# Attention kernel on eight cores: the low part of the exponentials computed in four operations, and the row maxima transposed before they are split

## The chip, the cores and the metric

The kernel runs on the 8 cores of one Trainium2 chip. Each core has TensorE (PE, with its weight loads shown as PEld), VectorE (DVE), ScalarE (ACT), GpSimd (POOL) and SyncE (SP, which here only issues DMAs). Every core holds all the weights and works on 4 of the 32 batches; nothing passes between cores. The metric is the time of one execution on the device in microseconds (us), of the slowest core.

## The reference, cut to what matters

A gated block on x (32 batches of 128 tokens, 256 features), with a context of the same shape:

```
h  = layernorm(x)
h1 = LN1(h  + MHA_A(h, h, h, mask_s))              # 16 heads of 16 features
h2 = LN2(h1 + MHA_B(h1, ctx, ctx, mask per batch))
h3 = LN3(h2 + relu(h2 @ ff_w1 + ff_b1) @ ff_w2 + ff_b2)
x1 = x + tanh(g_xattn) * h3
out = x1 + tanh(g_ffn) * bitlinear_ffn(layernorm(x1))   # ternary weights, 8-bit activations
MHA: w = softmax(where(mask == 0, -1e9, q k^T / 4)); out = (w v) @ wo + bo
```

## The kernel before, in words

Each core's 4 batches form two groups (g = 0 and 1, written "0:" and "1:" in the orders) of two batches (b = 0, 1). The work is cut into steps named by stage and part: Ap and Bp are the projections ahead of the two attentions, A and B the attentions, C the feed-forward, E the quantised feed-forward. Each engine runs its steps in an order written out by hand (ORDER), strictly one behind the other; semaphores join the engines. So a step that waits holds up all that stands behind it on its engine.

For one attention (A or B), one group and one batch b, the steps that the change touches are these.

- smax, four quarters of four heads: PE computes the masked scores with queries on the partitions (L786 or L789 for the mask, L793 for the products) into one of two PSUM banks, and DVE takes the negative maximum over the keys (L1152), so that after the fourth quarter nm[s] holds 128 queries x 16 heads in 32 bits.
- Splitting and M: right behind the fourth reduction DVE copies nm to bf16 (L1160, the high part), and subtracts that from nm (L1162, the low part), both into nm2, 16 columns each. PE transposes nm2 (L803, bf16, 128 x 128) into a PSUM bank. ACT copies it to mT (L997). DVE has no step M.
- scores, two halves of 8 heads: PE computes the scores again with keys on the partitions (L816 mask in stage A, L821 products), and adds the maxima by multiplying mT with a selector of heads, head_row (L823). Its first half waits until mT is there (read of step M). ACT takes the exponential twice, in 32 bits to e32 (L990, two buffers) and in 16 bits to ehi (L992, four buffers). POOL computes elo = e32 - ehi in one operation of 1024 columns (L1386).
- values, two halves: PE waits for the whole elo of that half and then runs, for each of 8 heads, three small products (L838 and L839 with ehi, L841 with elo). DVE then divides (L1171, L1173) and the steps O, W and N follow: transpose of the heads' outputs (L851, copy L577), output projection (L687, sum L1183), layer norm (L1112 to L1122 on DVE, a power on POOL at L1377 that writes lrs, L1191 and L1199 on DVE).

ACT waits, ahead of the exponential to e32, until the elo two halves earlier is done, as e32 has two buffers. Between its elo steps POOL's queue holds the powers (lrs) and, once a group, two additions of 128 x 256 (L1406). Setup work is mixed into DVE's order: set.gate scales LN3's weights by tanh (L1090, L1091), set.clip rounds the ternary weights (L1100, L1101), set.mean works on their means (L1094), 1:Ap.V writes the low part of V (L1130).

The pieces of the orders that the prediction speaks of, before the change:

```
PE:  0:A.scores.0.1 0:A.M.1 1:A.smax.0.0 1:A.smax.0.1 0:A.scores.1.0 1:A.smax.0.2
DVE: 0:A.smax.1.2 0:A.smax.1.3 1:A.smax.0.0 1:A.smax.0.1 0:set.mean.0 1:Ap.V 1:A.smax.0.2
PE:  1:A.smax.1.3 1:A.M.1 1:A.scores.1.0 0:set.mean.2 1:A.values.0.1 1:A.scores.1.1
DVE: 1:A.smax.1.3 1:Bp.K 0:Bp.Q 0:set.mean.2 1:A.values.0.1
ACT: 1:A.scores.0.1 1:A.M.1 0:set.scale.1 1:A.scores.1.0
```

Of the kernel before, what the change touches and what calls it, by code (L numbers as in the profile page):

```python
# [66 lines left out]
def evacuates(step):  # L67
# [7 lines left out]
    if step[0:2] == ("C", "F"):  # L75
# [81 lines left out]
        1:A.O.0 0:B.smax.0.2 0:B.smax.0.3 1:A.W.0 1:A.values.1.1 0:B.smax.1.0 1:A.N.0 1:A.O.1 1:A.W.1
        0:B.smax.1.1 1:A.N.1 0:set.clip.1 1:Bp.Q 0:B.values.0.1 0:B.smax.1.2 0:B.smax.1.3 0:B.O.0
        0:set.clip.2 0:B.W.0 0:B.N.0 0:set.scales 1:B.smax.0.0 1:B.smax.0.1 1:B.smax.0.2 1:B.smax.0.3
        1:B.smax.1.0 1:B.smax.1.1 0:B.values.1.1 0:C.F.0.1 1:B.smax.1.2 0:B.O.1 1:B.smax.1.3 0:B.W.1  # L160
        0:B.N.1 0:C.F2.0 0:C.stats.0 1:B.values.0.1 1:B.O.0 0:C.apply.0 0:E.norm.0 0:E.quant.0 1:B.W.0
        0:C.F.1.1 1:B.N.0 0:E.GU.0.0 0:C.F2.1 0:E.GU.0.1 0:C.stats.1 0:E.R.0 0:E.GU.0.2 0:E.GU.0.3
        1:B.values.1.1 0:C.apply.1 1:B.O.1 0:E.norm.1 1:C.F.0.1 0:E.quant.1 0:E.Q2.0 1:B.W.1 1:C.F2.0
        1:B.N.1 1:C.stats.0 0:E.GU.1.0 1:C.apply.0 0:E.GU.1.1 1:E.norm.0 1:E.quant.0 0:E.GU.1.2
        1:C.F.1.1 0:E.GU.1.3 0:E.R.1 0:E.DN.0.2 1:E.GU.0.0 0:E.Q2.1 1:C.F2.1 1:C.stats.1 1:E.GU.0.1
        1:C.apply.1 1:E.GU.0.2 1:E.norm.1 1:E.GU.0.3 1:E.quant.1 1:E.R.0 1:E.Q2.0 0:E.DN.1.2 1:E.GU.1.0
# [1287 lines left out]
```

## Time and profile before

| what | value |
|---|---|
| median of 3 runs | 192.51 us (191.36 to 192.84) |
| the profiled execution's own time | 192.83 us |
| its span on the slowest core (core 7), first to last instruction | 191.0 us |
| spans of the eight cores | 185.4 to 191.0 us |
| busy on core 7: PE, PEld, DVE, ACT, POOL | 148.2, 115.7, 127.2, 83.1, 59.6 us |
| mean granted TensorE clock of the cores | 0.926 to 0.982 |

The span is that of one core; the time has 1.8 us around it. Busy time of PE is the sum of pipelined matmuls, so that it counts more than the array works. Idle time of an engine costs something only where the others wait for it.

### The profile page before, as it was taken

How to read it: one execution, taken by the hardware profiler on the slowest of the kernel's cores; microseconds unless marked ns; L12 is line 12 of the kernel's file. 1: busy time of each engine (PE TensorE's matmuls, PEld its weight loads, DVE VectorE, ACT ScalarE, POOL GpSimd, SP SyncE). 2: the span in 40 equal slices, each digit the busy share in tenths (PEclk: the TensorE clock that was granted, in tenths of full speed). 3: DMA queues.
4: the chain of work that ended last, by engine and by line, in shares of the span. 5: the costliest groups of instructions: out<-in, count | busy, mean ns of one | idle time of the engine just before them, and what ended most of it. 6: DMA issues, size and time to landing. Idle time of an engine off the chain costs nothing.

```text
span 191.0 us, 3581 instructions; the slowest of 8 cores (185.4 to 191.0 us)
## 1 busy us (share of the span) xinstructions
PE 148.2 (78%) x1362; PEld 115.7 (61%) x1362; DVE 127.2 (67%) x322; ACT 83.1 (43%) x117; POOL 59.6 (31%) x63
## 2 busy tenths in 40 slices
PE   0027998687797876798883979999999999964882
PEld 0015876455585754676662759988969859732461
DVE  0381247886795688339566872688979979879841
ACT  2042226305457945842291172535432363262661
POOL 7495000000756510573551144451451121011000
PEclk9999999979999999669699699999999999999558
DMA  4855694938709501479105100000000000000001
GB/s 126 202 199 160 225 122 50 145 74 175 265 3 137 197 0 40 101 254 211 60 2 91 22 0 5 0 3 0 0 0 3 0 3 0 29 0 3 27 2 53
DMA packets 8025, 14.29 MB, mean 75 GB/s; under 512 B 1456, under 2 KB 6214, under 8 KB 7369
## 3 DMA queue, kind: packets, MB, share of 16 engines
q1 hardware_dynamic: 7398, 13.92, 31.2%
q10 hardware_dynamic: 611, 0.15, 0.6%
q8 instruction: 11, 0.18, 0.4%
q14 instruction: 5, 0.04, 0.1%
HBM read 9.34 MB, written 0.54 MB: 52 GB/s over the span
## 4 chain that ended last, share of the span: by engine, by line
PE 43%; DVE 16%; issue 15%; POOL 10%; ACT 8%; DMA 6%; SPq 1%; POOLq 0%; DVEq 0%; ACTq 0%
PE lin_C L687 10%; POOL elo L1386 7%; PE lin_B L687 7%; PE lin_A L687 4%; DMA late<-in_pairs 3%; DMA stk_K<-qk_AK 3%; ACT ehi L992 2%; PE lin_C L897 2%; PE lin_B L676 2%; POOL lrs L1377 2%; DVE nm_A L1152 2%; ACT e L990 2%; PE smax L793 2%; DVE h L1199 1%; PE st L823 1%
## 5 line engine op out<-in xcount | busy, mean ns | idle before, releaser
L1386 POOL TENSOR_TENSOR elo<-e,ehi 128x1024 f16<-128x1024 f32 x16 | 35.0, 2185 | 55.5 <-ACT ehi L992 55.5
L1377 POOL TENSOR_TENSOR lrs<-lve,neghalf 128x1 f32<-128x1 f32 (+1 forms) x18 | 10.9, 606 | 54.3 <-DVE lve L1122 54.3
L821 PE MATMUL st<-stk_Q,stk_K 128*128 128x128 f16 x128 | 18.6, 231 | 0.0
L1152 DVE TENSOR_REDUCE nm_B<-smax 128x4 f32<-128x512 f32 x16 | 10.7, 685 | 7.7 <-PE smax L793 7.6
L990 ACT ACTIVATE e<-st,xcol 128x1024 f32<-128x1024 f32 x8 | 8.9, 1116 | 15.8 <-PE st L823 15.8
L793 PEld LDWEIGHTS smax<-stk_K,stk_Q 128*128 128x128 f16 x128 | 10.6, 104 | 5.1 <-issue 1.7
L821 PEld LDWEIGHTS st<-stk_Q,stk_K 128*128 128x128 f16 x128 | 13.4, 104 | 0.2
L793 PE MATMUL smax<-stk_K,stk_Q 128*128 128x128 f16 x128 | 13.2, 228 | 0.0
L1152 DVE TENSOR_REDUCE nm_A<-smax 128x4 f32<-128x512 f32 x16 | 10.5, 685 | 3.5 <-PE smax L793 3.4
L990 ACT ACTIVATE e<-st 128x1024 f32<-128x1024 f32 x8 | 8.2, 1022 | 8.4 <-PE st L823 8.4
L838 PE MATMUL av<-vhi_all,ehi 128*128 128x17 f16 x128 | 11.0, 171 | 0.7 <-POOL elo L1386 0.6
L838 PEld LDWEIGHTS av<-vhi_all,ehi 128*128 128x128 f16 x128 | 10.2, 96 | 1.6 <-POOL elo L1386 1.1
L841 PE MATMUL av<-vhi_all,elo 128*128 128x17 f16 x128 | 11.0, 171 | 0.0
L729 PE MATMUL lin_C<-ident,h 128*128 128x128 f32 x8 | 1.7, 350 | 11.1 <-DVE h L1309 11.1
L841 PEld LDWEIGHTS av<-vhi_all,elo 128*128 128x128 f16 x128 | 10.0, 96 | 0.0
L823 PE MATMUL st<-mT_A,head_row 128*128 128x128 bf16 x64 | 9.8, 233 | 0.0
L687 PE MATMUL lin_B<-hT_C,w 128*128 128x128 f32 x64 | 9.3, 288 | 0.0
L816 PE MATMUL st<-mask_add,ident_huge 128*128 128x512 bf16 x16 | 6.6, 411 | 3.2 <-ACT ehi L992 2.8
L992 ACT ACTIVATE ehi<-st,xcol 128x1024 f16<-128x1024 f32 x8 | 8.9, 1108 | 0.0
L823 PE MATMUL st<-mT_B,head_row 128*128 128x128 bf16 x64 | 8.7, 229 | 0.0
L786 PE MATMUL smax<-mask_add,ident_huge 128*128 128x512 bf16 x16 | 6.5, 409 | 2.8 <-DVE nm_A L1152 1.7
L687 PEld LDWEIGHTS lin_B<-hT_C,w 128*128 128x128 f32 x64 | 8.4, 192 | 0.3
(263 smaller groups left out, 421.4 us busy)
## 6 DMA issues: line engine op xcount, KB each, us to landing
w<-in_ff_w SPq DMA_DIRECT2D x2, 1024.0 KB, 6.2
late<-in_pairs SPq DMA_DIRECT2D x2, 512.0 KB, 7.8
late<-in_w_gate SPq DMA_DIRECT2D x1, 1024.0 KB, 7.0
stk_Q<-qk_AQ SPq DMA_DIRECT2D x8, 128.0 KB, 4.1
stk_K<-qk_AK SPq DMA_DIRECT2D x8, 128.0 KB, 4.8
late<-in_w_up SPq DMA_DIRECT2D x1, 1024.0 KB, 8.5
stk_K<-qk_BK SPq DMA_DIRECT2D x8, 128.0 KB, 4.3
late<-in_w_down SPq DMA_DIRECT2D x1, 1024.0 KB, 6.6
```

Source lines behind the costliest of these rows:

```text
L687: mm = eng.matmul(dst, lhs(k), rhs(k), start=(start and k == 0), stop=(end and k == n_k - 1))
L793: mm = eng.matmul(bank[:, i * P:(i + 1) * P], stk[g, "Q"][:, h, tok], stk[g, "K"][:, h, tok], start=False, stop=True, skip_group_check=True)
L816: eng.matmul(st[:, k2 * 512:(k2 + 1) * 512], ident_huge[:, :], mbT.unsqueeze(1).to_broadcast([P, 4, P]), start=True, stop=True)
L821: eng.matmul(dst, stk[st_.g, "K"][:, h, tok], stk[st_.g, "Q"][:, h, tok], start=(s == "B"), stop=False, skip_group_check=True)
L823: mm = eng.matmul(dst, head_row[:, h, :], mT[s][:, b, :], start=False, stop=True, skip_group_check=True)
L838: eng.matmul(dst, high_e, vhi[s][st_.g][:, b, h, :], start=True, stop=False, skip_group_check=True)
L841: mm = eng.matmul(dst, low_e, vhi[s][st_.g][:, b, h, :], start=False, stop=True, skip_group_check=True)
L990: eng.activation(e32[:, (n - 1) % 2, :], st[:, :], ACT.Exp, scale=SCORE, bias=mask)
L992: eng.activation(ehi[:, (n - 1) % NE, :], st[:, :], ACT.Exp, scale=SCORE, bias=mask).then_inc(st_drained, 1)
L1152: eng.tensor_reduce(nm[s][:, b, 4 * part:4 * part + 4], smax[(turn - 1) % 2][:, :].rearrange("p (h k) -> p h k", h=4), AX_X, ALU.max, nega ...
L1377: eng.tensor_tensor(lrs[n][:, a:b], lve[n][:, a:b], neghalf[:, 0:b - a], ALU.pow).then_inc(ln_rstd[n], 1)
L1386: eng.tensor_tensor(elo[:, (k - 1) % NE, :], e32[:, (k - 1) % 2, :], ehi[:, (k - 1) % NE, :], ALU.subtract).then_inc(elo_ready, 1)
```

## The change

The step orders of PE, ACT, POOL and SP stay as they are. In DVE's order eight steps M are put in, one for each stage, group and batch. The maxima stay in 32 bits through the transpose: PE transposes nm itself (128 x 16, 32 bits) once the fourth reduction is done, ACT copies the 16 x 128 result to rows 0 to 15 of mT in bf16 (the high part), and DVE's new step M subtracts these rows from the PSUM bank and writes the low part into rows 32 to 47 of mT. Only then is the bank counted as drained, and with it mT as ready. The two DVE operations on 128 x 16 are gone. Separately, POOL computes elo in four operations of 256 columns, each with its own signal, and PE waits in the step values ahead of every second head for the quarter that it needs.

```diff
@@ order of DVE (cut)
-        0:A.smax.0.0 0:A.smax.0.1 1:Ap.K 0:A.smax.0.2 0:Bp.K 0:A.smax.0.3 0:A.smax.1.0 0:A.smax.1.1
-        0:set.bv.1 0:set.zero.3 0:A.smax.1.2 0:A.smax.1.3 1:A.smax.0.0 1:A.smax.0.1 0:set.mean.0 1:Ap.V
-        1:A.smax.0.2 1:A.smax.0.3 0:set.gate 0:A.values.0.1 1:A.smax.1.0 1:Bp.V 0:A.O.0 0:A.W.0
...
+        0:A.smax.0.0 0:A.smax.0.1 1:Ap.K 0:A.smax.0.2 0:Bp.K 0:A.smax.0.3 0:A.smax.1.0 0:A.M.0
+        0:A.smax.1.1 0:set.bv.1 0:set.zero.3 0:A.smax.1.2 0:A.smax.1.3 1:A.smax.0.0 1:A.smax.0.1
+        0:set.mean.0 1:Ap.V 0:A.M.1 1:A.smax.0.2 1:A.smax.0.3 0:set.gate 1:A.M.0 0:A.values.0.1
...
+        1:A.smax.1.1 0:set.clip.0 1:A.smax.1.2 1:A.smax.1.3 1:Bp.K 0:Bp.Q 1:A.M.1 0:set.mean.2
+        1:A.values.0.1 0:B.smax.0.0 0:B.smax.0.1 1:A.O.0 0:B.smax.0.2 0:B.smax.0.3 1:A.W.0 0:B.M.0
...
+        0:B.values.0.1 0:B.smax.1.2 0:B.smax.1.3 0:B.O.0 0:B.M.1 0:set.clip.2 0:B.W.0 0:B.N.0
+        0:set.scales 1:B.smax.0.0 1:B.smax.0.1 1:B.smax.0.2 1:B.smax.0.3 1:B.smax.1.0 1:B.M.0
+        1:B.smax.1.1 0:B.values.1.1 0:C.F.0.1 1:B.smax.1.2 0:B.O.1 1:B.smax.1.3 0:B.W.1 0:B.N.1 0:C.F2.0
+        1:B.M.1 0:C.stats.0 1:B.values.0.1 1:B.O.0 0:C.apply.0 0:E.norm.0 0:E.quant.0 1:B.W.0 0:C.F.1.1
@@ max_rows (PE)
-                eng.wait_ge(max_ready[s], G * st_.g + b + 1)
-                eng.transpose(bank[:, :].bitcast(BF16)[:, 0:P], nm2[s][:, b, :], identb[:, :]).then_inc(fill, 1)
+                eng.wait_ge(smax_drained, count("smax", st_.g, (s, "smax", b, 3)))
+                eng.transpose(bank[0:NH, 0:P], nm[s][:, b, :], ident[:, :]).then_inc(fill, 1)
@@ values (PE)
-                eng.wait_ge(elo_ready, n)
                 for i in range(8):
+                    if i % (8 // EPARTS) == 0:
+                        eng.wait_ge(elo_ready, (n - 1) * EPARTS + i // (8 // EPARTS) + 1)
@@ scores and M (ACT)
-                    wait(eng, elo_ready, n - 2)
+                    wait(eng, elo_ready, (n - 2) * EPARTS)
...
-                    eng.activation(mT[s][:, b, :], bank[:, :].bitcast(BF16)[:, 0:P], ACT.Copy).then_inc(drain, 1)
+                    eng.activation(mT[s][0:NH, b, :], bank[0:NH, 0:P], ACT.Copy).then_inc(max_hi[s], 1)
@@ smax and M (DVE)
-                    eng.tensor_copy(nm2[s][:, b, 0:NH], nm[s][:, b, :]).then_inc(max_hi[s], 1)
-                    eng.wait_ge(max_hi[s], G * g + b + 1)
-                    eng.tensor_tensor(nm2[s][:, b, NH:2 * NH], nm[s][:, b, :], nm2[s][:, b, 0:NH],
-                                      ALU.subtract).then_inc(max_ready[s], 1)
+                elif what == "M":
+                    bank, fill, drain, before, after = st_.job()
+                    eng.wait_ge(max_hi[s], G * g + b + 1)
+                    eng.tensor_tensor(mT[s][LO:MROWS, b, :], bank[0:NH, 0:P], mT[s][0:NH, b, :],
+                                      ALU.subtract).then_inc(drain, 1)
@@ scores (POOL); EPARTS = 4
-                    eng.tensor_tensor(elo[:, (k - 1) % NE, :], e32[:, (k - 1) % 2, :], ehi[:, (k - 1) % NE, :],
-                                      ALU.subtract).then_inc(elo_ready, 1)
+                    for q in range(EPARTS):
+                        at = slice(q * 1024 // EPARTS, (q + 1) * 1024 // EPARTS)
+                        eng.tensor_tensor(elo[:, (k - 1) % NE, at], e32[:, (k - 1) % 2, at], ehi[:, (k - 1) % NE, at],
+                                          ALU.subtract).then_inc(elo_ready, 1)
```

The selector head_row picks rows h and 32 + h in place of h and 16 + h, and POOL clears mT once in place of nm2.

## Rows read from the trace of the kernel before

**Rows 1.** Page, part 4: the chain that ended last, share of the span by engine.
```profile
PE 43%; DVE 16%; issue 15%; POOL 10%; ACT 8%; DMA 6%; SPq 1%; POOLq 0%; DVEq 0%; ACTq 0%
```

**Rows 2.** Waits on core 7: engine, line, releaser; us in total, times, longest.
```profile
POOL elo L1386 <- ACT ehi L992: 55.5, 13, 28.4
...
PE lin_B L803 <- DVE nm_B L1162: 2.6, 1, 2.6
...
PEld av L838 <- POOL elo L1386: 1.1, 2, 0.7
```

**Rows 3.** Groups by line and form: count, busy us and mean ns, idle before.
```profile
L1406 POOL TENSOR_TENSOR x<-x,ln_all 128x256 f32<-128x256 f32 x4 | 2.8, 722 | 0.0
...
L1173 DVE TENSOR_TENSOR o_A<-av,rsum 128x256 f32<-128x256 f32 x4 | 1.7, 424 | 0.1
```

**Rows 4.** Timeline of DVE, 47 to 53 us: start, us, what, idle before.
```profile
47.84 1.29 DVE L1152 TENSOR_REDUCE nm_A<-smax 128x4 f32<-128x512 f32 x2
...
49.52 0.17 DVE L1162 TENSOR_TENSOR nm_A<-nm_A 128x16 bf16<-128x16 f32 x1
50.72 1.29 DVE L1152 TENSOR_REDUCE nm_A<-smax 128x4 f32<-128x512 f32 x2 [1.02 <-PE smax L793]
...
52.31 0.69 DVE L1130 SCALAR_TENSOR_TENSOR vlo_A<-lin_C,vhi_all 128x512 f16<-128x512 f32 x1
```

**Rows 5.** Timeline of PE, 49 to 53 us.
```profile
49.84 0.22 PE L803 MATMUL lin_B<-identb,nm_A 128*128 128x128 bf16 x1 [1.04 <-DVE nm_A L1162]
...
51.01 0.39 PE L816 MATMUL st<-mask_add,ident_huge 128*128 128x512 bf16 x1
...
52.34 0.38 PE L786 MATMUL smax<-mask_add,ident_huge 128*128 128x512 bf16 x1
```

**Rows 6.** Timeline of ACT, 50 to 53 us.
```profile
50.66 0.29 ACT L997 ACTIVATE mT_A<-lin_B 128x128 bf16<-128x128 bf16 x1
```

**Rows 7.** Timeline of all engines, 76 to 79 us.
```profile
76.21 0.28 ACT L997 ACTIVATE mT_A<-lin_B 128x128 bf16<-128x128 bf16 x1
76.33 0.68 DVE L1138 SCALAR_TENSOR_TENSOR qk_BQ<-lin_C,qk_BQ 128x512 f16<-128x512 f32 x1
...
76.54 0.39 PE L816 MATMUL st<-mask_add,ident_huge 128*128 128x512 bf16 x1 [0.37 <-ACT mT_A L997]
...
78.37 1.01 ACT L990 ACTIVATE e<-st 128x1024 f32<-128x1024 f32 x1
```

**Rows 8.** Timeline of POOL, one of the sixteen elo.
```profile
126.31 2.12 POOL L1386 TENSOR_TENSOR elo<-e,ehi 128x1024 f16<-128x1024 f32 x1
```

**Rows 9.** Timeline of DVE, operations of 256 columns beside an elo.
```profile
126.44 2.27 DVE L1199 SCALAR_TENSOR_TENSOR h<-res_B,lrs,ln_all 128x256 f32<-128x256 f32 x1 [0.51 <-POOL lrs L1377]
...
137.18 2.20 DVE L1191 SCALAR_TENSOR_TENSOR res_B<-res_B,lmv,ln_all 128x256 f32<-128x256 f32 x1
139.42 0.49 DVE L1199 SCALAR_TENSOR_TENSOR h<-res_B,lrs,ln_all 128x256 f32<-128x256 f32 x1
```

**Rows 10.** Timeline of PE, 128 to 130 us: step M, first of values, next step.
```profile
128.21 0.22 PE L803 MATMUL lin_B<-identb,nm_B 128*128 128x128 bf16 x1
...
128.49 0.18 PE L838 MATMUL av<-vhi_all,ehi 128*128 128x17 f16 x1
...
129.11 0.44 PE L722 MATMUL lin_A<-ident,h 128*128 128x128 f32 x2
```

**Rows 11.** Stretches of core 7: length; busy us (x) of PE, PEld, DVE, ACT, POOL; PEclk, DMA share, GB/s.
```profile
102.00:104.00 2.00, 0.00 (x0) 0.00 (x0) 1.91 (x5) 0.00 (x0) 0.00 (x0) 1.00 0.69 153
104.00:106.00 2.00, 1.11 (x5) 0.83 (x6) 1.27 (x3) 0.28 (x1) 0.00 (x0) 0.76 1.02 109
106.00:108.00 2.00, 2.00 (x11) 1.51 (x10) 1.97 (x3) 0.00 (x0) 0.00 (x0) 0.50 0.04 8
129.00:142.00 13.00, 12.74 (x114) 11.10 (x111) 10.49 (x31) 6.79 (x9) 5.90 (x5) 1.00 0.00 0
142.00:165.00 23.00, 22.39 (x195) 18.03 (x195) 20.25 (x65) 9.01 (x16) 2.82 (x6) 1.00 0.01 2
```

More of the change, by code:

```diff
@@ L49 @@
 QROWS = 4 * DH
+LO, MROWS = 2 * NH, 3 * NH
 VA = DH + 1
@@ L61 @@
 NE = 4
+EPARTS = 4
 EVACUATES = {
@@ L157 @@
[L157 to L166, printed above, removed]
@@ L167 @@
-        1:E.GU.1.1 1:E.R.1 1:E.GU.1.2 1:E.GU.1.3 1:E.Q2.1 1:E.DN.0.2 1:E.DN.1.2
+        0:A.smax.0.0 0:A.smax.0.1 1:Ap.K 0:A.smax.0.2 0:Bp.K 0:A.smax.0.3 0:A.smax.1.0 0:A.M.0
+        0:A.smax.1.1 0:set.bv.1 0:set.zero.3 0:A.smax.1.2 0:A.smax.1.3 1:A.smax.0.0 1:A.smax.0.1
+        0:set.mean.0 1:Ap.V 0:A.M.1 1:A.smax.0.2 1:A.smax.0.3 0:set.gate 1:A.M.0 0:A.values.0.1
+        1:A.smax.1.0 1:Bp.V 0:A.O.0 0:A.W.0 0:A.values.1.1 0:A.O.1 0:A.N.0 0:A.W.1 0:A.N.1 0:set.mean.1
+        1:A.smax.1.1 0:set.clip.0 1:A.smax.1.2 1:A.smax.1.3 1:Bp.K 0:Bp.Q 1:A.M.1 0:set.mean.2
@@ new lines @@
+        1:A.values.0.1 0:B.smax.0.0 0:B.smax.0.1 1:A.O.0 0:B.smax.0.2 0:B.smax.0.3 1:A.W.0 0:B.M.0
+        1:A.values.1.1 0:B.smax.1.0 1:A.N.0 1:A.O.1 1:A.W.1 0:B.smax.1.1 1:A.N.1 0:set.clip.1 1:Bp.Q
+        0:B.values.0.1 0:B.smax.1.2 0:B.smax.1.3 0:B.O.0 0:B.M.1 0:set.clip.2 0:B.W.0 0:B.N.0
+        0:set.scales 1:B.smax.0.0 1:B.smax.0.1 1:B.smax.0.2 1:B.smax.0.3 1:B.smax.1.0 1:B.M.0
+        1:B.smax.1.1 0:B.values.1.1 0:C.F.0.1 1:B.smax.1.2 0:B.O.1 1:B.smax.1.3 0:B.W.1 0:B.N.1 0:C.F2.0
+        1:B.M.1 0:C.stats.0 1:B.values.0.1 1:B.O.0 0:C.apply.0 0:E.norm.0 0:E.quant.0 1:B.W.0 0:C.F.1.1
@@ new lines @@
+        1:B.N.0 0:E.GU.0.0 0:C.F2.1 0:E.GU.0.1 0:C.stats.1 0:E.R.0 0:E.GU.0.2 0:E.GU.0.3 1:B.values.1.1
+        0:C.apply.1 1:B.O.1 0:E.norm.1 1:C.F.0.1 0:E.quant.1 0:E.Q2.0 1:B.W.1 1:C.F2.0 1:B.N.1
+        1:C.stats.0 0:E.GU.1.0 1:C.apply.0 0:E.GU.1.1 1:E.norm.0 1:E.quant.0 0:E.GU.1.2 1:C.F.1.1
+        0:E.GU.1.3 0:E.R.1 0:E.DN.0.2 1:E.GU.0.0 0:E.Q2.1 1:C.F2.1 1:C.stats.1 1:E.GU.0.1 1:C.apply.1
+        1:E.GU.0.2 1:E.norm.1 1:E.GU.0.3 1:E.quant.1 1:E.R.0 1:E.Q2.0 0:E.DN.1.2 1:E.GU.1.0 1:E.GU.1.1
@@ L168 @@
+        1:E.R.1 1:E.GU.1.2 1:E.GU.1.3 1:E.Q2.1 1:E.DN.0.2 1:E.DN.1.2
     """,
@@ L250, in idle @@
         return step[1] in ("smax", "values", "W", "F2") or step[1:2] + step[3:] in (("GU", 1), ("GU", 3), ("DN", 2))
-    return step[1] in ("M", "scores", "TQ") or step[1:2] + step[3:] in (("values", 0), ("DN", 0), ("DN", 1))
+    return step[1] in ("scores", "TQ") or step[1:2] + step[3:] in (("values", 0), ("DN", 0), ("DN", 1))
 CHAINS = (
     [(e, [(s, what, b) for b in range(G)]) for s in "AB" for e, what in (
-        ("ACT", "M"), ("ACT", "O"), ("DVE", "W"), ("DVE", "O"), ("DVE", "N"), ("POOL", "W"))]
+        ("ACT", "M"), ("ACT", "O"), ("DVE", "M"), ("DVE", "W"), ("DVE", "O"), ("DVE", "N"), ("POOL", "W"))]
     + [(e, [(s, "smax", b, q) for b in range(G) for q in range(4)]) for s in "AB" for e in ("PE", "DVE")]
@@ L428, in build @@
         nm = {s: sb(f"nm_{s}", [P, G, NH], F32) for s in "AB"}
-        nm2 = {s: sb(f"nm2_{s}", [P, G, P], BF16) for s in "AB"}
         mT = {s: sb(f"mT_{s}", [P, G, P], BF16) for s in "AB"}
@@ L522, in build @@
         max_hi = {s: sem(f"max_hi_{s}") for s in "AB"}
-        max_ready = {s: sem(f"max_ready_{s}") for s in "AB"}
         st_filled, st_drained, elo_ready = sem("st_filled"), sem("st_drained"), sem("elo_ready")
@@ L996, in unit_step @@
                     wait(eng, st_filled, count("scores", g - 1, (s, "scores", b, 1)))
-                    eng.activation(mT[s][:, b, :], bank[:, :].bitcast(BF16)[:, 0:P], ACT.Copy).then_inc(drain, 1)
+                    if g == 0 and b == 0:
+                        eng.wait_ge(u_heads, N_HEADS)
+                    eng.activation(mT[s][0:NH, b, :], bank[0:NH, 0:P], ACT.Copy).then_inc(max_hi[s], 1)
                 elif what == "O":
@@ L1311, in _ @@
                     i_.then_inc(ln_out[0], 1)
-                elif name in ("smax", "values", "O", "W", "N"):
+                elif name in ("smax", "M", "values", "O", "W", "N"):
                     unit_step(st_, *st_.step)
@@ L1317, in _ @@
                     feed(st_, *st_.step[1:])
-                elif lane_of(st_.step) and name not in ("M", "scores"):
+                elif lane_of(st_.step) and name != "scores":
                     prep(st_, what[0], name)
```

11 lines of the change are left out of this document (2 added, 9 removed).

## The prediction

> **What bounds the kernel now.** I read the chain of waits by engine first. No engine has it to itself: PE holds 43% of it, DVE 16%, and POOL 10% [rows 1]. The reader is to see a kernel that is partly a relay between engines and partly a PE queue. The stretches tell the two apart: from 129 to 142 us PE is busy 12.74 of 13.00 us, and from 142 to 165 us 22.39 of 23.00 us, so that there PE is the bound; from 102 to 104 us PE does nothing at all while DVE is busy 1.91 us [rows 11]. Between about 40 and 110 us the kernel is such a relay: scores on PE, maxima on DVE, transpose on PE, copy on ACT, scores again on PE, exponentials on ACT, their low part on POOL, values on PE.
>
> Next the list of waits, for the two things that the change touches. The low part of the exponentials: POOL itself waits 55.5 us in 13 places for ACT's second exponential, and PE waits for POOL's result only 1.1 us in two places [rows 2]. POOL is far from saturated, and its result is mostly there before PE gets to it. The maxima: PE waits 2.6 us in one place for DVE's split of a stage B maximum [rows 2], and 1.04 us at 49.84 us for one of stage A [rows 5]. So the split of the maxima does stand on the path at some places, the elo hardly.
>
> **The change part by part: the chain of the maxima.** Removed from DVE, behind each fourth reduction: a copy and a subtraction of 128 x 16. In the unit at 49 us the last reduction ends at 47.84 + 1.29 = 49.13, the subtraction at 49.52 + 0.17 = 49.69 [rows 4], and PE transposes at 49.84 [rows 5]. With the transpose straight behind the reduction, PE starts it some 0.55 us earlier. The 32-bit transpose is a form of which no row with 16 columns stands here; I bound its extra cost between -0.1 (16 columns of weights are less than the 0.22 us transpose of 128 [rows 5] has to load) and +0.2 (twice as long), take +0.1, and so keep 0.45 us of the gain.
>
> Added: the subtraction now runs on DVE behind ACT's copy, 16 rows by 128 columns out of PSUM. Its price lies between 0.17 us (16 columns [rows 4]) and 0.42 us (256 columns out of PSUM [rows 3]); by columns it is 0.17 + 112/240 x 0.25 = 0.29 us, which I take. What matters more is where it stands in DVE's order, since PE's scores wait for it.
>
> *Unit 0:A, batch 1.* In the order, M stands behind two more reductions, set.mean.0 and 1:Ap.V. Today ACT copies the transposed maxima at 50.66 [rows 6] and PE starts the scores at 51.01 [rows 5], while DVE goes through the two reductions from 50.72 and ends 1:Ap.V at 52.31 + 0.69 = 53.00 [rows 4]. After the change DVE does the same work 0.45 us earlier and reaches M at 52.55, long after ACT's copy; M ends at 52.85, and PE, which took 0.12 to 0.15 us to see DVE's signal (49.69 to 49.84), starts the scores at 52.95 instead of 51.01: 1.9 us later. Nothing covers it: behind the scores PE's queue holds the reductions of the other group (52.34 today [rows 5]) and all the rest, and ACT's exponentials and POOL's elo wait for these scores. DVE's next reduction waits for PE too. Bounds: 1.6 us if M and the signal are short, 2.2 us if the transpose gains nothing.
>
> *Unit 1:A, batch 1.* M stands behind 1:Bp.K and 0:Bp.Q. ACT's copy comes at 76.21 as today, since the second exponential ends just before. DVE's 0:Bp.Q starts at 76.33 [rows 7], 0.30 us earlier without the split, and the next operation of DVE can start 0.6 us behind it, at 76.63; M ends at 76.92, PE starts at 77.04 against 76.54 [rows 7]. A step of scores takes 52.34 - 51.01 = 1.33 us [rows 5], so ACT could start its exponential at 78.55 in place of 78.37, when it comes free today [rows 7]: +0.2 us.
>
> *The other six.* 0:A batch 0: M stands ahead of a reduction on DVE that is next in the chain, one subtraction, +0.3 us. For the other five the scores start behind longer work of PE (values, a feed-forward step, or an output projection), or the DVE work that follows the M is late anyway; the two operations removed pay for the one added. I take 0, between -0.4 (the PE wait of 2.6 us [rows 2] shortened by the split) and +0.6 (one M late behind a layer norm's statistics).
>
> **The elo in quarters.** One operation of 1024 columns takes 2.12 us [rows 8]. A quarter costs between 2.12/4 = 0.53 us (no cost of its own) and 0.72 us (the mean of POOL's additions of 256 columns [rows 3]); I take 0.70, nearest to the row of that size. Four take 2.8 us: the first quarter is ready 1.4 us earlier, the last 0.67 us later. PE needs 24 products for eight heads, and behind the last quarter only 6. The 24 run in 129.11 - 128.49 = 0.62 us [rows 10], the 6 so in 0.15. So where PE waits for elo, the end of values moves by +0.67 - 0.45 = +0.2 us, between -0.45 and +0.3. POOL's longer queue is hidden: it waits for ACT and DVE nearly everywhere.
>
> I count two places. At 113 us, where one of the waits of [rows 2] falls, +0.2 us. Around 128 us the elo that begins at 126.31 [rows 8] ends at 128.43, just as PE comes to it behind the transpose at 128.21 [rows 10]. Here DVE's layer norm step at 126.44 took 2.27 us [rows 9] against 0.49 for the same operation at 139.42 [rows 9]: it stood until POOL's elo ended. With quarters it gets in after the first and holds up the other three by its 0.49; the elo then ends at 128.43 + 0.67 + 0.49 = 129.6, its values at 129.7 against 129.11 [rows 10]. I take +0.5 us; it reaches the end in full, as PE is the bound from 129 us on [rows 11]. Both ends: -0.4 (quarters without own cost) and +0.7.
>
> That DVE stands for as long as POOL's operation runs is what the Trainium skill says in "SBUF — State Buffer", section "SBUF: two separate sides": DVE operations with two SBUF inputs and POOL operations lock a shared port pair, and the loser stands for the whole instruction. By that rule four short operations let DVE in earlier, the mechanism of the second rival below. The trace agrees (2.27 us beside an elo of 2.12).
>
> **The sum.** 1.9 + 0.2 + 0.3 + 0 + 0.2 + 0.5 = 3.1 us. On the profiled execution's own time, 192.83 us (span 191.0 on the slowest core and 1.8 around it; 0.32 above the median of 192.51), this gives 195.9 us. Its own range, with 1.6 to 2.2, 0 to 0.4, 0.1 to 0.5, -0.4 to 0.6 and -0.6 to 1.0, is 194 to 197.5.
>
> **Rivals.** *The clock falls as well.* PE would stand some 2.4 us ahead of the late scores (50.5 to 52.95). In the trace PE stood 2.6 us for the maxima before 104.33 [rows 2], and the granted clock then went from 1.00 to 0.76 and to 0.50, that is to 1.2 GHz [rows 11]. For it: the same pause. Against: after the shorter pause of 1.04 us [rows 5] PE's matmuls kept their length. Price: PE's lost share of those stretches, 0.24 x 2 + 0.50 x 2 = 1.5 us, up to twice that: 197.4 to 198.9 us.
>
> *The released port makes it faster.* Place: the layer norm steps of DVE beside an elo, at 126.44 and 137.18, 2.27 and 2.20 us instead of 0.49 each [rows 9]; price 1.78 + 1.71 = 3.5 us, if both are on the path, as the chain's step at 126.44 is. It decides if the late M is absorbed by PE's pauses before 110 us, 2.6 us in one of them [rows 2]: then 192.83 + 0.7 - 3.5 = 190.0 us. Against: at 126.44 PE still works on the feed-forward until 128.21 [rows 10], so that only about 0.4 of the 1.78 us can show.
>
> *The change is hidden.* The late M is absorbed by the pauses, and the quarters gain what they cost: 192.83 + 0.2 + 0.3 = 193.3 us. For it: the PE pauses up to 110 us. Against: these are waits for DVE and ACT work that starts from the same late scores, and so they shift with them.
>
> **How the numbers follow.** Forecast 195.9 us: 0.45. Clock as well, 198: 0.22. Hidden, 193.3: 0.20. Released port, 190.0: 0.13. The 8-in-10 range goes from 192.4, which takes in most of the hidden case, to 198.7; the likeliest case alone is 194 to 197.5. About 1% is what a measurement of this kernel can tell from no change: slower than 194.4 us takes nearly all of the first two cases, 0.67; within 1% takes the hidden case, 0.20; faster than 190.6 takes 0.13.
>
> **What would show each step.** Right: in the new trace, PE's scores of unit 0:A batch 1 wait some 2 us for DVE's M, which ends behind 1:Ap.V; the transpose there follows the fourth reduction within 0.2 us; M takes about 0.29 us and an elo quarter 0.66 to 0.72; the DVE steps of 2.2 us beside an elo shrink below 1.2. Wrong: PE's scores there start no later than 0.5 us behind the same point of before, or a stretch before 110 us is shorter by the same amount; or quarters of 0.53 us, with values that end earlier; or more PE stretches at half clock than before, which would speak for the first rival.

## The result and the profile after

The changed kernel takes 196.33 us (median of four runs, against 192.62 us for the kernel before beside it): a ratio of 1.0196, 95% interval 1.0147 to 1.0244. One of the four runs, of 209.49 us, fell into a slower state of the chip, with a granted clock of 0.805 to 0.883 on cores 0 to 3; it counts in the median and not in the ratio. The forecast was 195.9 us. The profiled execution took 196.19 us; its cores do not agree with each other, and that turns out to be the key. The view of cores, span and mean granted clock:

```profile
core 0: 191.4 us, clock 0.964
core 1: 187.5 us, clock 0.973
core 2: 193.8 us, clock 0.938
core 3: 190.8 us, clock 0.964
core 4: 191.8 us, clock 0.947
core 5: 191.6 us, clock 0.964
core 6: 194.4 us, clock 0.917
core 7: 187.3 us, clock 0.973
```

First the place where the forecast put the loss, the scores of unit 0:A batch 1. The timeline of PE on core 6 (start, us, what, idle time before it and its releaser) answers to [rows 5]:

```profile
48.89 0.27 PE L804 MATMUL lin_B<-ident,nm_A 128*16 128x128 f32 x1 [0.23 <-DVE nm_A L1156]
...
49.77 0.39 PE L794 MATMUL smax<-stk_K,stk_Q 128*128 128x128 f16 x4
52.41 0.39 PE L817 MATMUL st<-mask_add,ident_huge 128*128 128x512 bf16 x1 [2.24 <-DVE mT_A L1161]
52.63 0.22 PE L822 MATMUL st<-stk_Q,stk_K 128*128 128x128 f16 x1
...
53.03 0.31 PE L824 MATMUL st<-mT_A,head_row 128*128 128x128 bf16 x1
53.13 0.63 PE L817 MATMUL st<-mask_add,ident_huge 128*128 128x512 bf16 x1
```

and the timeline of DVE of the same core answers to [rows 4]:

```profile
47.45 1.29 DVE L1156 TENSOR_REDUCE nm_A<-smax 128x4 f32<-128x512 f32 x2
49.76 1.29 DVE L1156 TENSOR_REDUCE nm_A<-smax 128x4 f32<-128x512 f32 x2 [1.02 <-PE smax L794]
...
51.35 0.69 DVE L1134 SCALAR_TENSOR_TENSOR vlo_A<-lin_C,vhi_all 128x512 f16<-128x512 f32 x1
...
52.07 0.28 DVE L1161 TENSOR_TENSOR mT_A<-lin_B,mT_A 16x128 bf16<-16x128 f32 x1
55.52 0.69 DVE L1156 TENSOR_REDUCE nm_A<-smax 128x4 f32<-128x512 f32 x1 [3.17 <-PE smax L794]
```

The chain runs as forecast: the reductions end at 47.45 + 1.29 = 48.74, the 32-bit transpose starts 0.15 us later and takes 0.27 us (the 16-bit one took 0.22 [rows 5]), and DVE reaches M only behind the next two reductions and 1:Ap.V, at 52.07. M takes 0.28 us (0.29 forecast), and PE stands 2.24 us for it. What the sum left out is in the last two lines of the PE fence: within 0.8 us of the start of the scores the same matmuls grow from 0.39 to 0.63 us and from 0.22 to 0.31. The stretches of core 6 (length; busy us of PE, PEld, DVE, ACT, POOL; PEclk, DMA share, GB/s) show why:

```profile
50.00:52.00 2.00, 0.16 (x3) 0.00 (x0) 1.92 (x6) 0.77 (x2) 1.29 (x3) 1.00 0.31 123
52.00:54.00 2.00, 1.59 (x15) 1.21 (x16) 0.32 (x2) 0.00 (x0) 1.26 (x3) 0.75 0.00 0
54.00:56.00 2.00, 2.00 (x15) 1.45 (x14) 0.48 (x1) 1.34 (x2) 0.00 (x0) 0.50 0.04 8
56.00:58.00 2.00, 2.00 (x12) 1.75 (x10) 1.84 (x4) 0.78 (x3) 1.32 (x3) 0.90 0.00 0
```

PE does nothing for almost two microseconds, and then works from about 53 to 56 us at a granted clock of 0.50, that is at 1.2 GHz: over the four stretches 2 x (0.25 x 2 + 0.50 x 2 + 0.10 x 2) = 3.4 us at that level. In the kernel before, the granted clock from 46 to 62 us is 1.00 on all eight cores. This is the first rival of the prediction.

But it is so on six cores only. On core 1 (and on core 7 likewise) PE stands just as long, and the clock holds. The timeline of PE on core 1:

```profile
47.59 0.39 PE L794 MATMUL smax<-stk_K,stk_Q 128*128 128x128 f16 x4
50.22 0.39 PE L817 MATMUL st<-mask_add,ident_huge 128*128 128x512 bf16 x1 [2.25 <-DVE mT_A L1161]
...
50.89 0.38 PE L817 MATMUL st<-mask_add,ident_huge 128*128 128x512 bf16 x1
```

and the stretches of core 1:

```profile
48.00:50.00 2.00, 0.00 (x0) 0.00 (x0) 1.89 (x7) 0.55 (x2) 1.50 (x3) 1.00 0.00 0
50.00:52.00 2.00, 1.78 (x24) 1.43 (x25) 0.16 (x1) 0.24 (x1) 1.04 (x2) 1.00 0.00 0
52.00:54.00 2.00, 2.00 (x15) 1.70 (x13) 1.38 (x3) 1.88 (x4) 0.23 (x1) 1.00 0.03 8
```

Cores 1 and 7 are the two with spans of 187.5 and 187.3 us; the other six need 190.8 to 194.4. Part of that is that these two come to the place some 2 us earlier after their first instruction. So I take, on each core, the time from ACT's second exponential (the start of the one to e32 for unit 0:A batch 0, second half, the last step of the chain that the late M doesn't touch) to the end of the span, and call it the rest. I worked it out from the traces of all kernels; it stands in a table behind the experiments. Before, its median over the cores is 140.2 us. After, it is 141.0 and 141.1 us on cores 1 and 7, and 142.7 to 145.7 (median 143.3) on the six where the clock fell. So one and the same execution sets the two prices apart: the wait alone +0.9 us against the median core of before, the half clock another 2.2 us on the median of the six. These medians mix cores whose clock also fell differently often at other places; behind the table of the experiments cores are compared that are alike in this.

The other places. Of the waits of core 6, these answer to [rows 2] (us in total, times, longest):

```profile
POOL elo L1387 <- ACT ehi L994: 55.8, 12, 28.9
...
PE st L817 <- DVE mT_A L1161: 3.6, 3, 2.2
...
PE lin_B L804 <- DVE nm_B L1156: 2.2, 1, 2.2
```

PE now waits for an M of stage A, 3.6 us in three places, a wait that was not there before; its wait for the stage B maxima shrank from 2.6 to 2.2 us; POOL waits for ACT as ever.

The elo in quarters, the group of the page and POOL's timeline around 130 us (in time later by the loss, so this is the elo of [rows 8]):

```profile
L1387 POOL TENSOR_TENSOR elo<-e,ehi 128x256 f16<-128x256 f32 x64 | 43.2, 706 | 55.8 <-ACT ehi L994 55.8
```

```profile
124.60 2.56 POOL L1387 TENSOR_TENSOR elo<-e,ehi 128x256 f16<-128x256 f32 x4 [2.78 <-ACT ehi L994]
...
130.27 2.73 POOL L1387 TENSOR_TENSOR elo<-e,ehi 128x256 f16<-128x256 f32 x4
```

A quarter is recorded with 0.71 us (0.70 forecast), but four of them with 2.56 us, not 2.8: the records overlap, and from start to start a quarter takes (2.56 - 0.71) / 3 = 0.62 us. The last quarter is therefore 0.44 us later than the one operation of 2.12 us [rows 8], not 0.67. The Trainium skill, "Perfetto Trace Analysis", section "GPSIMD Engine Instruction", says that a recorded span of that engine is unreliable and that one should time from start to start; the trace agrees (0.71 recorded, 0.62 apart). Beside such elo, DVE's layer norm steps shrank as forecast, from 2.27 and 2.20 us [rows 9] to 0.81 and 0.75:

```profile
130.40 0.81 DVE L1198 SCALAR_TENSOR_TENSOR h<-res_B,lrs,ln_all 128x256 f32<-128x256 f32 x1 [0.51 <-POOL lrs L1376]
...
141.22 0.75 DVE L1190 SCALAR_TENSOR_TENSOR res_B<-res_B,lmv,ln_all 128x256 f32<-128x256 f32 x1
```

### The profile page after: what moved, and what is told of

Its sections match the earlier page's. It is cut to its first block and busy times, and to the rows that moved or that the text cites. A ratio compares the mean times of both kernels' runs of the same rounds, so it can differ in the third digit from the quotient of the medians.

```text
span 194.4 us, 3616 instructions; the slowest of 8 cores (187.3 to 194.4 us)
## 1 busy us (share of the span) xinstructions
PE 149.5 (77%) x1357; PEld 116.7 (60%) x1362; DVE 123.6 (64%) x314; ACT 82.8 (43%) x117; POOL 67.9 (35%) x111
## 5 line engine op out<-in xcount | busy, mean ns | idle before, releaser
L1387 POOL TENSOR_TENSOR elo<-e,ehi 128x256 f16<-128x256 f32 x64 | 43.2, 706 | 55.8 <-ACT ehi L994 55.8
L822 PE MATMUL st<-stk_Q,stk_K 128*128 128x128 f16 x128 | 19.7, 240 | 0.6 <-DVE mT_B L1161 0.6
L1156 DVE TENSOR_REDUCE nm_B<-smax 128x4 f32<-128x512 f32 x16 | 10.7, 685 | 7.9 <-PE smax L794 7.8
L794 PEld LDWEIGHTS smax<-stk_K,stk_Q 128*128 128x128 f16 x128 | 11.3, 110 | 5.4 <-issue 2.2
L822 PEld LDWEIGHTS st<-stk_Q,stk_K 128*128 128x128 f16 x128 | 13.9, 109 | 0.9 <-DVE mT_B L1161 0.7
L794 PE MATMUL smax<-stk_K,stk_Q 128*128 128x128 f16 x128 | 14.1, 240 | 0.0
L840 PE MATMUL av<-vhi_all,ehi 128*128 128x17 f16 x128 | 11.6, 172 | 0.8 <-POOL elo L1387 0.8
L817 PE MATMUL st<-mask_add,ident_huge 128*128 128x512 bf16 x16 | 7.1, 443 | 6.3 <-DVE mT_A L1161 3.6
L843 PE MATMUL av<-vhi_all,elo 128*128 128x17 f16 x128 | 11.5, 171 | 0.0
L824 PE MATMUL st<-mT_A,head_row 128*128 128x128 bf16 x64 | 10.9, 250 | 0.0
L824 PEld LDWEIGHTS st<-mT_A,head_row 128*128 128x128 bf16 x64 | 7.3, 113 | 2.5 <-issue 1.1
```

The source lines that it names most:

```text
L794: mm = eng.matmul(bank[:, i * P:(i + 1) * P], stk[g, "Q"][:, h, tok], stk[g, "K"][:, h, tok], start=False, stop=True, skip_group_check=True)
L817: eng.matmul(st[:, k2 * 512:(k2 + 1) * 512], ident_huge[:, :], mbT.unsqueeze(1).to_broadcast([P, 4, P]), start=True, stop=True)
L822: eng.matmul(dst, stk[st_.g, "K"][:, h, tok], stk[st_.g, "Q"][:, h, tok], start=(s == "B"), stop=False, skip_group_check=True)
L824: mm = eng.matmul(dst, head_row[:, h, :], mT[s][:, b, :], start=False, stop=True, skip_group_check=True)
L840: eng.matmul(dst, high_e, vhi[s][st_.g][:, b, h, :], start=True, stop=False, skip_group_check=True)
L843: mm = eng.matmul(dst, low_e, vhi[s][st_.g][:, b, h, :], start=False, stop=True, skip_group_check=True)
```

## The experiments

The theory after the result: the late M of unit 0:A batch 1 makes PE pause; the clock falls behind the pause; and this, rather than the wait itself, is most of the loss. Rivals: the wait itself carries it; the new form of the maxima (32 bits, an operation of DVE out of PSUM) does; the quarters do. The ratios below are against the kernel before, run beside each experiment, each with its 95% interval.

**e1_m_early.** One word of DVE's order moves three places forward, past one reduction, the column means and 1:Ap.V:

```diff
-1:A.smax.0.0 1:A.smax.0.1 0:set.mean.0 1:Ap.V 0:A.M.1
+1:A.smax.0.0 0:A.M.1 1:A.smax.0.1 0:set.mean.0 1:Ap.V
```

> The changed kernel with one step moved in DVE's order: M of unit 0:A batch 1 stands between the first two reductions of the other group, ahead of set.mean.0 and 1:Ap.V. Theory (the late M is the loss, and the clock that falls behind it): the scores of that unit start some 1.2 us earlier than in the changed kernel (PE waits about 1.0 us for DVE instead of 2.24), PE's matmuls behind them keep 0.22 us instead of 0.31, and the time falls by 1.2 to 2.7 us, to 193.6 to 195.1 us. Rival (the loss comes from the other seven M or from the elo in quarters): 196.0 to 196.6 us, no change.

Measured: 191.9 us, ratio 0.9991 (0.9951 to 1.0032). All of the loss is gone, 4.4 us between the medians and 3.9 by the ratios (1.0196 against 0.9991), more than the theory expected. The wait did not vanish. PE on core 3:

```profile
49.47 0.39 PE L817 MATMUL st<-mask_add,ident_huge 128*128 128x512 bf16 x1 [0.98 <-DVE mT_A L1161]
...
50.15 0.38 PE L817 MATMUL st<-mask_add,ident_huge 128*128 128x512 bf16 x1
```

A pause of 0.98 us stays, and behind it the second wide matmul takes 0.38 us, not 0.63; from 46 to 62 us the clock is 1.00 on all cores. The place of that one operation carries the loss. Whether by the wait or by the clock, this run can't tell, as it took away both.

**e2_quarters_alone.** The kernel before with only the parts of the diff that split the elo (the loop over four slices on POOL, and the waits on its semaphore by PE and ACT).

```diff
-eng.wait_ge(elo_ready, n)
 for i in range(8):
+    if i % (8 // EPARTS) == 0:
+        eng.wait_ge(elo_ready, (n - 1) * EPARTS + i // (8 // EPARTS) + 1)
```

> The kernel before with the elo in four operations and PE's waits for the quarters, and nothing of the maxima's change. Theory (PE hardly waits for elo, and the DVE steps freed beside it have PE's feed-forward step late behind them): within 0.6 us of the kernel before, 192.0 to 193.2 us, though DVE's 2.2 us steps beside an elo shrink below 1 us. Rival (the released port gains): 189 to 191 us. Rival (longer elo costs): 193.3 to 194 us.

Measured: 191.27 us, ratio 0.9949 (0.991 to 0.9987). The median lies between the expected ranges, below that of the theory and above that of a gain. The quarters cost nothing; whether they gain is taken up behind the table.

**e3_maxima_alone.** The changed kernel with the elo in one operation.

```diff
-EPARTS = 4
+EPARTS = 1
```

> The changed kernel with elo in one operation of 1024 columns again: the maxima's change alone. Theory: all of the loss is here, 195.7 to 197.0 us, and the DVE steps of about 2.2 us beside an elo are back. Rival (half of the loss is the quarters'): 194.0 to 195.0 us.

Measured: 195.4 us, ratio 1.0185 (1.0123 to 1.0246). The median is 0.3 us below the expected range, but the ratio is that of the whole change within its interval: the whole loss is in the maxima. Here, too, the clock falls on six cores of eight: the rest is 142.8 to 144.0 us on these, and 141.3 and 141.2 us on cores 4 and 6, where it holds.

**e4_pause_filled.** The changed kernel, M as late as before, with seven matmuls of 512 columns in PE's pause. They write into the bank of the scores, which the scores then overwrite; they compute nothing that is used.

```diff
+if (s, st_.g, b, hf) == ("A", 0, 1, 0):
+    wait(eng, st_drained, count("scores", st_.g, st_.step, 0))
+    for _ in range(7):
+        eng.matmul(st[:, 0:512], ident_huge[:, :], mb.unsqueeze(1).to_broadcast([P, 4, P]),
+                   start=True, stop=True)
```

> The changed kernel with seven matmuls of 512 columns more on PE in the pause ahead of the late scores of unit 0:A batch 1; what they write to the bank of the scores is overwritten. The late M stays. Theory (of some 3.2 us of delay behind this point, 1.8 are the wait and 1.4 the half clock that follows the pause): the clock stays at full there, PE's matmuls keep 0.22 us, and the time falls by 1 to 1.5 us, to 194.8 to 195.3 us. Rival (the clock there is hidden or falls anyway): 196.0 to 196.6 us.

Measured: 192.93 us, ratio 1.0059 (1.0015 to 1.0103). PE on core 3:

```profile
50.07 1.68 PE L812 MATMUL st<-mask_add,ident_huge 128*128 128x512 bf16 x7 [0.53 <-ACT ehi L999]
51.80 0.39 PE L822 MATMUL st<-mask_add,ident_huge 128*128 128x512 bf16 x1
...
52.47 0.38 PE L822 MATMUL st<-mask_add,ident_huge 128*128 128x512 bf16 x1
```

The scores are as late as on the two cores of the changed kernel that kept their clock (their exponential starts 1.6 us later behind the one ahead of it than in the kernel before, median of the cores; 1.6 there too). But the matmuls keep 0.38 us, and the time falls by 196.33 - 192.93 = 3.4 us between the medians, or, as the two kernels were not run beside each other, from 1.0196 to 1.0059 of the kernel before, 2.6 us. What is left, 0.6% or 1.1 us, is the wait. This run decides between wait and clock: the clock is 2.6 to 3.4 of the 3.7 us of loss, about twice what I had expected of it. Not all of it need stem from the one place: between 46 and 125 us a core of e4 stands at half clock for 6.4 us in the mean, a core of the kernel before for 9.0 (table below), so that e4 was spared some half clock elsewhere as well.

**f4_late_old_form.** The kernel before, with the old 16-bit split of that one batch taken out of its reduction's step and put behind the column means, and PE's transpose directly ahead of the scores.

```diff
-0:A.scores.0.1 0:A.M.1 1:A.smax.0.0 1:A.smax.0.1 0:A.scores.1.0
+0:A.scores.0.1 1:A.smax.0.0 1:A.smax.0.1 0:A.M.1 0:A.scores.1.0
...
 eng.memset(carrier[:, :], 0.0).then_inc(u_sw, 1)
+if n == 0:
+    split("A", 0, 1)
```

> The kernel before, with nothing of the change but the place: the old 16-bit split of the maxima of unit 0:A batch 1 is taken out of the fourth reduction's step and put behind the column means (0:set.mean.0), ahead of 1:Ap.V, and TensorE's transposition of it goes directly ahead of its scores. The 32-bit transposition and the subtraction from PSUM are not in it, nor the quarters. Scores there should then start at 52.3 to 52.8 us, as in the changed kernel (52.41), with a pause of TensorE of some 2 us ahead. Theory 'a pause there drops the clock, and the half clock is the price': half-clock rows right behind the pause, and 195.3 to 197 us. Theory 'the price is in the new form of the maxima (32 bits, an operation of VectorE from PSUM)': the scores late by 1.5 us, no more, and 192.8 to 193.8 us.

Measured: 196.08 us, ratio 1.0193 (1.016 to 1.0226): the loss of the change, without anything of the change but the lateness. The theory of the new form falls. The dose was larger than planned, though. PE on core 5:

```profile
53.33 0.22 PE L802 MATMUL lin_B<-identb,nm_A 128*128 128x128 bf16 x1 [3.57 <-DVE nm_A L1151]
53.91 0.61 PE L815 MATMUL st<-mask_add,ident_huge 128*128 128x512 bf16 x1 [0.37 <-ACT mT_A L996]
```

PE stood 3.57 and 0.37 us, and all eight cores fell to half clock behind it. So this run shows that lateness by itself is enough, but not how much of it is wait. Why it was so late stands on DVE and POOL, core 5, 50 to 54 us:

```profile
50.87 2.10 DVE L1149 CAST nm_A<-nm_A 128x16 bf16<-128x16 f32 x1
...
53.01 0.17 DVE L1151 TENSOR_TENSOR nm_A<-nm_A 128x16 bf16<-128x16 f32 x1
```

```profile
50.83 2.12 POOL L1392 TENSOR_TENSOR elo<-e,ehi 128x1024 f16<-128x1024 f32 x1 [1.41 <-ACT ehi L991]
```

A copy of 16 columns took 2.10 us, against 0.17 for the same form at 41.35 us in the same trace: an elo of 1024 columns had started 0.04 us ahead of it, and the copy ends at 52.97, the elo at 52.95.

**f1_early_whole.** e1_m_early with the elo in one operation (`EPARTS = 1`).

> Maxima in the new form with the subtraction of unit 0:A batch 1 early (as in e1_m_early), but the difference of the exponentials in one operation of 1024 columns. Theory 'the clock is all of the loss, and the quarters are worth a little': 192.2 to 192.9 us, 0.3 to 0.9 above e1_m_early, clock full behind the scores at 51 us. Rival 'the quarters are worth nothing': 191.6 to 192.2. Rival 'the early subtraction alone doesn't do it, the quarters hid the rest of the wait': half clock there and over 194.

Measured: 192.9 us, ratio 1.0038 (1.0005 to 1.0071); PE's pause there 0.89 us, the clock full. The last rival falls: the early M does it without the quarters. Of the quarters it says little, since its interval overlaps that of e1_m_early.

**f2_both_m_early.** e1_m_early with the M of unit 1:A batch 1 one place earlier as well.

```diff
-1:Bp.K 0:Bp.Q 1:A.M.1
+1:Bp.K 1:A.M.1 0:Bp.Q
```

> As e1_m_early, with the subtraction of unit 1:A batch 1 also one place earlier on VectorE (behind 1:Bp.K, ahead of 0:Bp.Q). In the changed kernel the chain there was some 0.8 us later than before and that was given back by 110 us. Theory 'that step lies beside other work': 191.5 to 192.1 us, the same as e1_m_early within 0.3. Rival 'it is on the path': 0.5 to 1.0 below it, 190.9 to 191.4.

Measured: 192.49 us, ratio 0.9999 (0.9969 to 1.003). The median is 0.6 us above that of e1_m_early and above both expected ranges, but the ratios are the same within their intervals. On the cores whose clock is full there, the exponential of that unit starts behind the one ahead of it by 4.21 us in the kernel before, 4.33 in e1 and 3.96 in f2, so that the move gained 0.4 us at the spot; nothing of it shows in the time.

**f3_halves_alone.** e2_quarters_alone with `EPARTS = 2`.

> The kernel before with the difference of the exponentials in two operations of 512 columns. Four of 256 alone gave 191.27. Each operation costs some 0.1 us over its columns (2.55 us for four against 2.12 for one), so two take 2.2 to 2.35 us. Theory 'the gain is the released port of SBUF, by gaps between operations': one gap in place of three, 191.6 to 192.3. Rival 'the gain is the earlier first part for the values': the first half after 1.1 us in place of 0.64, 191.2 to 191.8. Rival 'nothing was gained': 192.3 to 192.8.

Measured: 191.33 us, ratio 0.9966 (0.9934 to 0.9998). The median lies in the range of the earlier first part, but the interval, 190.8 to 192.1 us, reaches over both ways to a gain, so that it can't tell them apart.

**g1_early_fills and g2_quarters_fills.** If a pause at 50 us costs 2.6 to 3.4 us by its half clock, do the pauses ahead of the other half-clock stretches, near 76 and 103 us [rows 11], cost as much? Both runs fill PE's pause ahead of two more transposes, with matmuls into the transpose's bank; g1 on e1_m_early, g2 on e2_quarters_alone (6 and 8 in place of 5 and 9). The matmuls compute nothing that is used.

```diff
 wait(eng, drain, before)
+for _ in range({("A", 1, 1): 5, ("B", 0, 1): 9}.get((s, st_.g, b), 0)):
+    eng.matmul(bank[:, :], ident_huge[:, :], mb.unsqueeze(1).to_broadcast([P, 4, P]),
+               start=True, stop=True)
```

> e1_m_early with TensorE's two later pauses ahead of a transposition of maxima filled as well, each by matmuls of 512 columns into the bank of the transposition, which then overwrites them: five ahead of unit 1:A batch 1 (it waited 1.03 us at 74 us) and nine ahead of unit 0:B batch 1 (2.10 us at 102.9 us). These matmuls compute nothing that is used. In e1_m_early some 3.5 us at half clock follow each of the two. Theory 'a pause of TensorE, however it comes, costs a half-clock stretch, and each is worth 1 to 2.4 us': 188.5 to 190.9 us, below e1_m_early by 1.0 to 3.4, and no half clock at 104 to 108 us. Rival 'other pauses close by drop the clock all the same, or the stretches there lie beside other work': 191.5 to 192.3 us, as e1_m_early.

> The kernel before with the quarters (as e2_quarters_alone, 191.27 us) and the same two pauses filled: six matmuls ahead of the transposition of unit 1:A batch 1 (1.45 us of pause at 76.5 us) and eight ahead of that of unit 0:B batch 1 (2.58 us at 104 us). They compute nothing that is used. Theory of the clock: 188.0 to 190.2 us, below e2_quarters_alone by 1 to 3. Rival 'beside other work, or dropped all the same at another pause': 190.8 to 191.7 us.

Measured: 191.81 us, ratio 1.0006 (0.9972 to 1.004), for g1, and 192.56 us, 1.0054 (1.0015 to 1.0092), for g2. The rival held for g1: nothing gained. g2 is above both of its expected ranges: its interval lies above that of e2_quarters_alone (0.991 to 0.9987), so that the filling cost about 1% there, and why is not shown. PE of g1 on core 4, and its stretches, show where it went:

```profile
99.95 2.10 PE L804 MATMUL lin_B<-mask_add,ident_huge 128*128 128x512 bf16 x9
102.16 0.28 PE L807 MATMUL lin_B<-ident,nm_B 128*16 128x128 f32 x1
...
109.29 0.41 PE L723 MATMUL lin_A<-ident,h 128*128 128x128 f32 x2 [2.32 <-DVE kd L1113]
```

```profile
104.00:106.00 2.00, 1.35 (x19) 1.06 (x18) 1.97 (x3) 0.70 (x1) 0.00 (x0) 1.00 0.13 13
106.00:108.00 2.00, 0.97 (x10) 0.56 (x10) 1.47 (x6) 1.42 (x2) 0.74 (x2) 1.00 0.00 0
108.00:110.00 2.00, 0.61 (x3) 0.31 (x4) 1.91 (x6) 0.26 (x1) 2.00 (x3) 1.00 0.00 0
110.00:112.00 2.00, 2.00 (x21) 1.97 (x20) 1.03 (x2) 0.12 (x1) 0.69 (x2) 0.54 0.00 0
```

The filling kept the clock at 1.00 where it fell before [rows 11], and the exponential of the scores there starts 1.8 us sooner than in e1 (medians of the cores). But DVE is no sooner: it is busy 1.97, 1.47 and 1.91 us of each 2, PE soon stands 2.32 us for it, and the clock falls behind that pause instead. Counted over the cores, part of the half clock was removed and not only moved: between 46 and 125 us it lasts 5.1 us in the mean of the cores of g1 and 8.5 in e1, behind 125 us 5.9 and 3.4. Even so the rest has a median of 140.6 us in g1, 139.8 in e1. Less half clock at these places bought no time.

The rest, from ACT's second exponential to the end of the span, in us, worked out from the traces (one profiled execution of each kernel):

| kernel | time | clock at 46 to 62 us | at half clock from 46 to 125 us, mean of the cores | rest: median of eight cores (lowest to highest) |
|---|---|---|---|---|
| before | 192.62 | full on 8 | 9.0 | 140.2 (138.5 to 142.3) |
| changed | 196.33 | full on 2 | 11.9 | 142.7 (141.0 to 145.7) |
| e3_maxima_alone | 195.4 | full on 2 | 11.5 | 143.9 (141.2 to 144.0) |
| f4_late_old_form | 196.08 | full on none | 10.7 | 145.0 (143.7 to 145.7) |
| e4_pause_filled | 192.93 | full on 8 | 6.4 | 141.0 (139.8 to 142.8) |
| e1_m_early | 191.9 | full on 8 | 8.5 | 139.8 (139.4 to 141.8) |
| f1_early_whole | 192.9 | full on 8 | 10.7 | 141.3 (140.9 to 142.1) |
| e2_quarters_alone | 191.27 | full on 8 | 9.8 | 140.4 (139.7 to 140.7) |

The medians of two kernels with the early M, e1 and f1, lie 1.5 us apart, so that they alone can't price a wait of 1 us. Cores with the same time at half clock can. Sixteen cores of the table have 6.8 us of it between 46 and 125 us, near 104 and near 77 or 91 us, and 3.4 us behind. Where the scores are late and the clock holds behind the pause (cores 1 and 7 of the changed kernel, 4 and 6 of e3, 2, 5, 6 and 7 of e4) the rest is 140.8 to 141.3 us; where they are late by 0.3 us at the most (core 4 of before, six cores of e1, core 6 of e2) it is 139.4 to 139.9 us. The wait alone is therefore worth some 1.3 us at the end (medians 141.1 and 139.75), in line with the 1.1 us that e4 has left. Cores 0, 3 and 5 of the changed kernel have 3.4 us at half clock more, those behind the pause, and a rest of 142.7 to 142.8: that half clock is worth 1.7 us. Cores 2, 4 and 6 have still more of it at later places and a rest of 143.8 to 145.7; why it falls there more often was not tested.

No version beat both kernels clearly. The quarters alone come closest, by 0.1 to 0.9%; yet with the maxima in the new form, late or early, the quarters make no difference that these intervals show (1.0196 and 1.0185; 0.9991 and 1.0038). The record shows where the 0.1 to 0.9% come from. Of the 21 runs of the kernel before that the ratio of e2 is taken against, 12 have a core with a mean granted clock of 0.927 or less, and their median is 192.6 us; the other nine have a median of 191.0. None of the 12 runs of e2 has such a core (its lowest is 0.951), and their median of 191.27 is no lower than that of the nine. So the gain is that no core falls so low; whether the quarters are the reason stays open.

## Why the forecast came out near, and which of its steps failed

The total came out near, 195.9 against 196.33 us, by luck: the half clock, 2.6 us or more of the loss, stood at nothing in the sum, and the terms that did stand in it came to less than their 3.1 us.

- *Unit 0:A batch 1, +1.9 us.* The local chain was right: M of 0.28 us, reached behind 1:Ap.V; a pause of 2.24 us (2.4 forecast); scores late by 1.6 us, the lower bound of the forecast, as e4 shows it free of the clock. "Nothing covers it" held for the most part: some 1.3 us of the 1.6 are left at the end on cores with the same half clock, 1.1 in the time of e4. The term was 0.6 to 0.8 us too large.
- *The clock, 0 us in the sum and 1.5 to 3 as a rival with a chance of 0.22.* This is the step that failed: the clock was kept out of the sum. It fell, on six cores of eight, and is worth 1.7 us on the cores where that is all that differs, 2.2 on the median of the six, and 2.6 to 3.4 us in the time, which the slowest core sets. The rival had the price right, and the forecast's own sign of it came true: 11.9 us at half clock on a core between 46 and 125 us, 9.0 before. The argument against it was the pause of 1.04 us after which the matmuls kept their length [rows 5]. That row is right (e1 repeats it with 0.98 us), but 2.4 us was far from it and close to the other row, the pause of 2.6 us behind which the clock fell [rows 2, 11]. By that nearer row the half clock belonged into the sum, or at least a larger chance to the rival. Of the 2.2 us some 1.6 arise by 56 us; the remainder appears between 74 and 82 us, where the next half-clock stretch lies differently, and that part was not tested by itself.
- *Unit 0:A batch 0, +0.3.* 0.1 us: from the end of the fourth reduction to the scores it is 1.25 us, and 1.15 before, on the cores whose clock is full there.
- *Unit 1:A batch 1, +0.2.* 0.1 us at the spot (4.33 against 4.21 us), and moving the M away from there changed nothing in the time (f2). The forecast's own figures don't give its 0.2 either: 77.04 + 1.33 = 78.37, the very time at which the exponential starts before.
- *The other five M, 0 (-0.4 to +0.6).* Nothing between 109 and 118 us: one exponential starts 0.3 to 0.5 us later behind the one ahead of it, the next 0.4 us sooner, in every kernel with the new maxima but g1, which pauses there. PE's wait for the stage B maxima shrank no more than from 2.6 to 2.2 us. Further on there is a cost inside the range: with the new maxima and no quarters (e3, f1) the two exponentials from 123 to 138 us take 14.73 us together, against 14.41 before, alike on all eight cores.
- *elo at 113 us, +0.2.* The quarters alone change nothing there (5.69 us from the exponential at 113 us to the next, in e2 as before): a last quarter 0.44 us later, not 0.67, costs what its shorter tail of values gains.
- *elo and layer norm at 128 us, +0.5.* Of the two exponentials from 123 to 138 us the first comes 0.14 us later in e2 and in the changed kernel. The second makes up for 0.05 us of it in the changed kernel and for 0.36 in e2, so that the quarters alone are 0.2 us ahead by then and the whole change 0.1 us behind. DVE got in after the first quarter, as said; POOL's four took 2.73 us with DVE in between, +0.6 and not +1.16.
- *The released port.* The steps of DVE did shrink (2.27 to 0.81 us), but where PE is the bound [rows 11] this bought little: at the most these 0.2 us, and f3 gains as much with two parts, so that it isn't shown to be the port.
- *The range.* Its lower end doesn't follow from its bounds: 192.83 + 1.6 + 0 + 0.1 - 0.4 - 0.6 = 193.5 us, not 194, and its two bounds for the elo, -0.45 and -0.4, add up to -0.85 and not -0.6. The result is far above either.

## What to carry to other kernels

On an engine that works in order, a cheap operation is priced by its place: 0.28 us of work three places too late cost 3.7 us here, and one word of the order gave them back. If a change makes a pause of PE, look for the pause in the same trace that is nearest to it in length, see whether the granted clock fell behind that one, and put the half clock into the sum if it did, with a chance, as two cores of eight kept their clock behind the same pause. Filling a pause paid where the chain behind it runs through PE itself (e4: 2.6 to 3.4 us); in g1, where DVE sets the pace, PE just waited for it a little later and the clock fell there, and g1 gained nothing (g2 lost about 1%). And before pricing a change by the medians of traces, compare cores with the same time at half clock: here that made 1.3 us out of the 0.8 that the medians gave for e4.

## What was not expected of the hardware

The same pause, 2.24 to 2.25 us on every core, in the same program and execution, was followed by half clock on six cores and not on two. The pause alone doesn't decide; which cores are spared differs from run to run (1 and 7 in the changed kernel, 4 and 6 in e3). The runs don't show what does.

A copy of 16 columns between two places in SBUF took 2.10 us when POOL's subtraction of 1024 columns had started 0.04 us ahead of it, so that here a very small operation took as long as a long one. The Trainium skill, "SBUF — State Buffer", section "SBUF: two separate sides", says that a GpSimd operation and a VectorE operation that runs in a two-port mode, or reads two SBUF inputs, share one port pair, and that whichever starts first has it for its whole instruction while the other stands. The rows of f4 agree (52.97 against 52.95 at the end); that this copy runs in a two-port mode is not shown by them.
